# A graph-attention layer with a quantised FFN: first unit by passes behind warming products, edge work moved, FFN gates ahead of ups

## The chip, the cores and the metric

The kernel runs on one core of one Trainium2 chip. Times are device microseconds (us) for one execution. Stretches within an execution are counted from its first profiled instruction. The program uses TensorE (PE in the profile), its weight loads (PEld), VectorE (DVE), ScalarE (ACT), GpSimd (POOL) and the DMA queue of the sync engine (SP).

## The reference, cut to what matters

```python
# N = 384 rows, 1024 features, 16 heads of 64, 6144 edges of 5 types, FFN width 352
xn = layernorm(x)
q, k, v = xn @ wq.T + bq, xn @ wk.T + bk, xn @ wv.T + bv
q2, k2, v2 = q @ wiq.T + biq, k @ wik.T + bik, v @ wiv.T + biv      # then split in heads
mask = full(-inf); mask[src, dst] = softplus(edge_type_weights)[edge_type - 1]   # last edge wins
attn = softmax(q2 @ k2.T / 8 + mask)
x = x + (attn @ v2) @ wo.T + bo

y = layernorm(x)
yq = round(y / s) * s clipped to int8 range, s = sigmoid(clip_x) * max|y| / 127
h = silu(yq @ quant(w_gate).T) * (yq @ quant(w_up).T)
hq = the same activation quantisation of h with its own maximum
out = x + hq @ quant(w_down).T
```

## The kernel before

The program is written engine by engine, with semaphores set and waited for by hand. Every fp32 product of the attention layer is made of three products of 'fp32r' parts: a value is split into a high part (a rounded copy) and a low part (the value less the high part), and `three` issues hi x hi, hi x lo and lo x hi into one PSUM bank (L491, L492, L493).

**Weights.** 56 units of 128x1024 weights pass through a ring of 4 buffers: V, V2, Q, Q2, K, K2 and WO, eight units each. SP loads `raw` (L292; load u waits for both parts of unit u-4). ScalarE makes the high part (`high_part`, L817), two units ahead of the unit TensorE works on. The low part (`low_part`) is made by GpSimd for the first eight units (L389, `POOL_FIRST` = 8) and by VectorE (L1030) for most of the others. A projection unit of TensorE waits for its low part (`lo_split`) and then runs 24 products of 384 columns, k by k. ScalarE and VectorE take its result as `yT_hi` (L867) and `yT_lo` (L1094).

**Start.** x lands in three row tiles. VectorE makes the statistics (L1061), ScalarE normalises tiles 0 and 1 (L827) and VectorE tile 2 (L1050). TensorE turns each tile with 8 transposes of 128x128 (L504) into banks 2 to 7. ScalarE copies each half bank group out as `xT_hi` (L841), and VectorE makes `xT_lo` from it (L1075). The first unit waits for `xT_ready`, that is, for xT_lo. VectorE then makes `keys` (L1079) from edge rows and looks for later edges with the same key, in eight steps of `find_doubles`, each one comparison (L1106) and one reduction (L1108); step i+1 stands ahead of `yT_lo` of V unit i. V2's first unit waits for low part 8 (VectorE) and for the y parts of V.

GpSimd, after its first three low parts, makes edge cells and values (L397 to L404), then low parts 3 to 7, then adds `bo` to the rows (L412, three operations), waits for VectorE's `alive`, and scatters the edges by 48 indirect DMAs into four layers in HBM, which it reads back (L441) for the mask. VectorE first uses them at L1235.

**Tail.** After the WO products the rows are normalised again (`normed2`, L982) and turned (L763) in the order `TURN_ORDER` = (0, 3, 1, 4, 2, 5), where a piece n is a half c = n // 3 of the features of row tile m = n % 3. Ahead of piece 2 stand: `spread_scales` for both halves (L733: ones x diagonal matrices of down scales, 8 fp32 products, so that the scales stand on all partitions), three products of `keep_warm` (L728, results unused), the top of |y| turned into a row (`top_as_row`, L740), reduced by VectorE (L1335) and spread (`spread_top`, L745). Then pieces are rounded (L988, L1356) and clipped (L1347) to bf16 integers. TensorE multiplies the gate weights piece by piece (L768, three tiles t), and after piece 4 the ups of row group 0 (256 rows); pieces 2 and 5 and the ups of row group 1 (128 rows) follow. ScalarE makes sigmoids (L996), VectorE multiplies gates (L1380) and ups (L1386) for each row group, takes the largest (L1392), and the second top goes the same way as the first (L1405, L740, L1335, L745), with `keep_warm(8)` on each side. Hidden values are rounded (L1413, L1006), the down products follow (L805), VectorE scales each block by `spread` (L1423), and the sums are stored. ScalarE copies the spread scales out of PSUM (L1002).

Of the kernel before, what the change touches and what calls it, by code (L numbers as in the profile page):

```python
# [38 lines left out]
def gnn_ffn(nc, x, weights, bias_cols, bo, edge_cols, edge_rows, type_weights, clips, w_gate_up, w_down, layers, out):  # L39
# [14 lines left out]
    with ExitStack() as ctx:  # L54
# [297 lines left out]
        def _(pool):  # L352
# [40 lines left out]
            for u in range(3):  # L393
                low_part(u)
# [10 lines left out]

            for u in range(3, POOL_FIRST):
                low_part(u)
# [80 lines left out]
        def _(pe):  # L488
# [5 lines left out]

            pe.wait_ge(ident_ready, 1)
            for n in range(2 * NT):
                m, c = n // 2, n % 2
                if m < NT - 1:
                    pe.wait_ge(norm_ready, m + 1)
                else:  # L500
                    pe.wait_ge(norm_last_ready, 1)
                for j in range(4):
                    k = 4 * c + j
                    mm = pe.transpose(bank[2 + n][:, j * P:(j + 1) * P], normed[:, m, k * P:(k + 1) * P], ident[:])  # L504
                mm.then_inc(norm_turned, 1)

            def project_unit(p, i):
# [8 lines left out]
                for k in range(KT):  # L516
                    if p == V and i == 0 and k % 4 == 0:
                        pe.wait_ge(xT_ready, 2 * NT if k else 2 * NT - 1)
                    if p == Q2 and i == 0 and k > KT - RING:
# [3 lines left out]
                               k == 0, k == KT - 1)  # L523
                mm.then_inc(unit_done, 1)
# [74 lines left out]
            for i in range(KT):  # L599
# [148 lines left out]
            for n in TURN_ORDER:  # L748
                c, m = n // NT, n % NT
                if n == 2:  # L750
                    pe.wait_ge(diagonals_ready, KT)
                    spread_scales(0)
                    pe.wait_ge(var_ready, 2 * NT)
                    spread_scales(1)
                    keep_warm(3, TOP_ROW_BANKS[0])
# [16 lines left out]
            for q, n in enumerate(TURN_ORDER):  # L772
                c, m = n // NT, n % NT
                pe.wait_ge(xq_ready, q + 1)
                for t in range(IT):
# [4 lines left out]
                    if n == 2:  # L780
                        pe.wait_ge(gates_used, t + 1)
                    mm = gate_up(0, t, range(4 * c, 4 * c + 4), slice(m * P, (m + 1) * P))
                    if n in (4, 5):
                        mm.then_inc(gates_done, 1)
                if n == 4:
                    for t in range(IT):
                        if t != 1:
                            pe.wait_ge(x_rounded, len(ACT_PIECES) - (t == 0))
                        gate_up(1, t, range(KT), ROW_GROUPS[0]).then_inc(ups_done, 1)
# [3 lines left out]
            pe.wait_ge(spread_ready, 2)  # L793
            keep_warm(8, SPREAD_BANKS[1])
            top_as_row(1)
            spread_top(1)
            keep_warm(8, SPREAD_BANKS[1])
# [12 lines left out]
        def _(act):  # L810
# [182 lines left out]
            def sigmoids(g):  # L993
                for t in range(IT):
                    act.wait_ge(gates_done, IT * g + t + 1)
                    act.activation(gate_s[:, t, ROW_GROUPS[g]], bank[GATE_UP_BANKS[0][t]][:, ROW_GROUPS[g]], ACT.Sigmoid,  # L996
                                   scale=act_scale[:, 0, t:t + 1]).then_inc(gate_sigmoid, 1)

            sigmoids(0)
            for b in range(2):  # L1000
                act.wait_ge(spread_done, b + 1)
                act.activation(spread[:, b * HALF:(b + 1) * HALF], bank[SPREAD_BANKS[b]], ACT.Copy).then_inc(spread_ready, 1)  # L1002
            sigmoids(1)
# [3 lines left out]
                .then_inc(hidden_rounded, 1)  # L1007

# [5 lines left out]
        def _(dve):  # L1014
# [361 lines left out]
            def gates(g):  # L1376
                for t in range(IT):
                    gate = gate_s[:, t, ROW_GROUPS[g]]
                    dve.wait_ge(gate_sigmoid, IT * g + t + 1)
                    dve.scalar_tensor_tensor(out=gate, in0=bank[GATE_UP_BANKS[0][t]][:, ROW_GROUPS[g]],  # L1380
                                             scalar=act_scale[:, 0, t:t + 1], in1=gate, op0=ALU.mult, op1=ALU.mult)                         .then_inc(gates_used, 1)
                dve.wait_ge(gates_used, IT * (g + 1))
# [12 lines left out]
            gates(0)  # L1395
# [3 lines left out]
            gates(1)  # L1399
# [20 lines left out]
            for b in range(2 * NT):  # L1420
                s = slice(b % 2 * HALF, (b % 2 + 1) * HALF)
                dve.wait_ge(down_done, b + 1)
                dve.scalar_tensor_tensor(out=ffn_out[:, b // 2, s], in0=bank[b], scalar=top[:, 5:6], in1=spread[:, s],  # L1423
# [61 lines left out]
```

## Time and profile before

| what | value |
|---|---|
| median of 3 runs | 346.21 us (346.03 to 347.14) |
| profiled execution | 347.02 us, of which 345.0 are the span |
| busy share of the span | TensorE 94%, VectorE 75%, ScalarE 52%, GpSimd 52% |
| granted TensorE clock | 9 tenths or more in all 40 slices, mean 0.998 |
| DMA | 46.01 MB, mean 133 GB/s |

The span is the time from the first to the last profiled instruction. Records of matmuls overlap, since they are pipelined: a record of 0.34 us can be followed by the next 0.17 us later, so the pace is read from starts, not from durations. A row of a time-ordered view merges equal instructions and gives the start of the first, the time from there to the end of the last, and their count; in brackets it names the idle time before it and what ended that.

### The profile page before, as it was taken

The page shows a single profiled execution, that of the slowest core. Times are in us where ns is not written, and L with a number is a line of the kernel's source. Part 1 is how long each engine was busy: PE and PEld are TensorE (multiplying, and loading weights), DVE is VectorE, ACT ScalarE, POOL GpSimd, SP SyncE. Part 2 cuts the span into 40 slices and gives each one's busy share as a digit, 9 for nine tenths or more (in the row PEclk, how much of TensorE's full clock was granted, in tenths as well). Part 3 has the DMA queues.
Part 4 walks back from the last instruction along what each step waited for, and adds up shares of the span by engine and source line. Part 5 has one row for each costly group of instructions (what it writes and reads, how often), then busy time and mean ns, then how long its engine had stood idle before and what let it go on. Part 6 is the DMA issues. An engine that isn't in the chain of part 4 may idle for free.

```text
span 345.0 us, 5390 instructions
## 1 busy us (share of the span) xinstructions
PE 324.3 (94%) x1956; PEld 299.8 (87%) x1957; DVE 259.6 (75%) x480; ACT 179.1 (52%) x293; POOL 179.0 (52%) x179
## 2 busy tenths in 40 slices
PE   0798999999999999999999999999999999999982
PEld 0698998788999999999999998999999878889761
DVE  4899999776558576976999286877687764668686
ACT  2832553242434355654333687779789862513610
POOL 5499794776777777300088534464467850110004
PEclk9999999999999999999999999999999999999999
DMA  7767636373453645873333461430335200000004
GB/s 278 278 204 265 238 129 233 110 258 116 148 176 100 229 148 182 280 235 126 123 123 122 112 185 25 108 92 18 105 106 169 94 30 0 1 2 0 2 0 182
DMA packets 18648, 46.01 MB, mean 133 GB/s; under 512 B 4048, under 2 KB 9024, under 8 KB 18624
## 3 DMA queue, kind: packets, MB, share of 16 engines
q1 hardware_dynamic: 14320, 38.56, 34.5%
q10 hardware_dynamic: 2096, 4.72, 4.0%
q0 software_dynamic: 2208, 2.42, 2.4%
q8 instruction: 15, 0.25, 0.3%
q14 instruction: 9, 0.07, 0.1%
HBM read 38.58 MB, written 3.96 MB: 123 GB/s over the span
## 4 chain that ended last, share of the span: by engine, by line
PE 82%; DVE 8%; POOL 4%; ACT 3%; issue 1%; DMA 1%; DVEq 0%; ACTq 0%; POOLq 0%
PE psum L491 23%; PE psum L493 23%; PE psum L492 23%; PE psum L630 5%; POOL w_lo L389 2%; PE psum L595 2%; PE psum L596 2%; PE psum L768 2%; DVE ffn_out L1423 1%; DVE pT_lo L1257 1%; ACT probs L895 1%; PE psum L504 1%; DMA rows<-x_rows 1%; PE psum L572 1%; DVE probs L1117 1%
## 5 line engine op out<-in xcount | busy, mean ns | idle before, releaser
L817 ACT ACTIVATE w_hi<-raw 128x1024 fp32r<-128x1024 f32 x56 | 58.5, 1052 | 16.6 <-PE psum L493 15.6
L491 PE MATMUL psum<-xT_hi,w_hi 128*128 128x384 f32 x192 | 64.9, 338 | 2.0 <-POOL w_lo L389 1.4
L433 POOL DMA_INDIRECT layer<-staged x48 | 55.0, 1146 | 22.1 <-issue 10.9
L493 PE MATMUL psum<-xT_hi,w_lo 128*128 128x384 f32 x192 | 64.5, 336 | 0.0
L492 PE MATMUL psum<-xT_lo,w_hi 128*128 128x384 f32 x192 | 64.5, 336 | 0.0
L389 POOL TENSOR_TENSOR w_lo<-raw,w_hi 128x1024 fp32r<-128x1024 f32 x19 | 48.7, 2574 | 26.0 <-ACT w_hi L817 24.2
L1030 DVE TENSOR_TENSOR w_lo<-raw,w_hi 128x1024 fp32r<-128x1024 f32 x37 | 49.5, 1344 | 8.8 <-ACT w_hi L817 8.5
L459 POOL TENSOR_SCALAR probs<-probs,row_inv 128x384 f32<-128x384 f32 x48 | 27.3, 586 | 38.2 <-DVE row_inv L1126 38.2
L867 ACT ACTIVATE yT_hi<-psum,bias 128x384 fp32r<-128x384 f32 x24 | 14.0, 582 | 58.9 <-PE psum L493 58.9
L491 PE MATMUL psum<-yT_hi,w_hi 128*128 128x384 f32 x128 | 43.2, 337 | 0.0
L493 PE MATMUL psum<-yT_hi,w_lo 128*128 128x384 f32 x128 | 43.0, 336 | 0.0
L492 PE MATMUL psum<-yT_lo,w_hi 128*128 128x384 f32 x128 | 43.0, 336 | 0.0
L491 PEld LDWEIGHTS psum<-xT_hi,w_hi 128*128 128x128 f32 x192 | 36.1, 188 | 2.8 <-POOL w_lo L389 1.7
L492 PEld LDWEIGHTS psum<-xT_lo,w_hi 128*128 128x128 f32 x192 | 36.1, 188 | 0.0
L493 PEld LDWEIGHTS psum<-xT_hi,w_lo 128*128 128x128 f32 x192 | 36.1, 188 | 0.0
L449 POOL TENSOR_TENSOR mask<-mask,picked 128x1152 f32<-128x1152 f32 x4 | 14.4, 3611 | 33.8 <-DVE picked L1132 33.8
L895 ACT ACTIVATE probs<-probs,neg_max 128x384 f32<-128x384 f32 x48 | 29.0, 606 | 2.6 <-DVE neg_max L1117 2.2
L1117 DVE CUSTOM_DVE_ANT_0 probs<-psum,mask 128x384 f32<-128x384 f32 x48 | 24.2, 554 | 6.8 <-PE psum L596 6.4
L491 PEld LDWEIGHTS psum<-yT_hi,w_hi 128*128 128x128 f32 x128 | 24.1, 188 | 0.2
L492 PEld LDWEIGHTS psum<-yT_lo,w_hi 128*128 128x128 f32 x128 | 24.1, 188 | 0.0
L1257 DVE TENSOR_TENSOR pT_lo<-psum,pT_hi 128x1152 fp32r<-128x1152 f32 x16 | 21.6, 1353 | 3.2 <-ACT pT_hi L954 3.2
L493 PEld LDWEIGHTS psum<-yT_hi,w_lo 128*128 128x128 f32 x128 | 24.1, 188 | 0.0
(175 smaller groups left out, 695.1 us busy)
## 6 DMA issues: line engine op xcount, KB each, us to landing
raw<-weights SPq DMA_DIRECT2D x56, 512.0 KB, 3.4
ffn_raw<-w_gate_up ACTq DMA_DIRECT2D x6, 512.0 KB, 4.6
layer<-picked SPq DMA_DIRECT2D x3, 576.0 KB, 7.2
rows<-x_rows SPq DMA_DIRECT2D x3, 512.0 KB, 4.1
k_hi<-k_hi SPq DMA_DIRECT2D x16, 96.0 KB, 3.1
k_lo<-k_lo SPq DMA_DIRECT2D x16, 96.0 KB, 3.2
ffn_raw<-w_down ACTq DMA_DIRECT2D x4, 352.0 KB, 5.5
out_rows<-rows SPq DMA_DIRECT2D x5, 256.0 KB, 2.0
```

Source lines behind the costliest of these rows:

```text
L389: pool.tensor_tensor(w_lo[:, r, :], raw[r][:], w_hi[:, r, :].bitcast(F32), ALU.subtract) \
L433: pool.indirect_dma_start(layers[g], bass.IndirectOffsetOnAxis(ap=staged[b][:, 0, g:g + 1], axis=0), staged[b][:, 1, g:g + 1], None).then_ ...
L459: pool.tensor_scalar(probs[h % 2][:, m, :], probs[h % 2][:, m, :], row_inv[:, h % 2, m:m + 1], 1.0, ALU.mult, ALU.mult).then_inc(probs_rea ...
L491: pe.matmul(out_ap, a_hi, b_hi, start=first, stop=False)
L492: pe.matmul(out_ap, a_hi, b_lo, start=False, stop=False)
L493: return pe.matmul(out_ap, a_lo, b_hi, start=False, stop=last)
L630: mm = pe.transpose(bank[3 + c][:, m * P:(m + 1) * P], probs[h % 2][:, m, c * P:(c + 1) * P], ident[:])
L817: act.activation(w_hi[:, r, :], raw[r][:], ACT.Copy).then_inc(hi_split, 1)
L895: act.activation(probs[b][:, m, :], probs[b][:, m, :], ACT.Exp, bias=neg_max[:, b, m:m + 1], scale=-1.0, accum_out=row_sum[:, b, m:m + 1]) ...
L1030: dve.tensor_tensor(w_lo[:, r, :], raw[r][:], f32(w_hi[:, r, :]), ALU.subtract).then_inc(lo_split, 1)
L1117: dve.tensor_tensor_reduce(out=probs[b][:, m, :], in0=bank[m][:, 0:N], in1=mask[:, m, :], scale=-SCALE, scalar=3.0e38, op0=ALU.add, op1=AL ...
L1257: dve.tensor_tensor(pT_lo[h % 2][:], psum[:, 3:3 + NT, 0:N], f32(pT_hi[h % 2][:]), ALU.subtract) \
```

## The change

The first V unit gets a function of its own, `first_unit`. It makes the same 24 products in three passes: w_hi x xT_hi as soon as the high parts of x are there, then w_lo x xT_hi, then w_hi x xT_lo. A function `warm_up` puts 26 products of 256 columns (bf16, results unused) ahead of the transposes of row tile 0, as soon as that tile of x has landed, and 8 ahead of those of tile 1. GpSimd's edge cells stand behind its eighth low part, not behind its third. In the FFN, all gate products stand ahead of all ups; sigmoids and gate multiplications take 384 columns at once. `spread_scales(0)` stands ahead of the second top and `spread_scales(1)` behind it; `keep_warm` is 6 ahead of the first top (3 before) and gone around the second. ScalarE's second copy of the spread scales stands behind its rounding of hidden values, and VectorE waits for the copy at each output block.

```diff
@@ gpsimd
             pool.wait_ge(norm_last_ready, 1)
-            for u in range(3):
+            for u in range(POOL_FIRST):
                 low_part(u)
...
             step(pool.tensor_tensor(cell_value[:, 1, :].bitcast(F32), edge_value[:, 0, :], edge_value[:, 2, :], ALU.add))
-
-            for u in range(3, POOL_FIRST):
-                low_part(u)
@@ tensor
+            def warm_up(count):
+
+                for _ in range(count):
+                    pe.matmul(bank[0][:, 0:2 * P], ident_b[:], ones[:].bitcast(BF16), start=True, stop=True)
+
             pe.wait_ge(ident_ready, 1)
+            pe.wait_ge(x_landed[0], 16)
+            warm_up(26)
             for n in range(2 * NT):
                 m, c = n // 2, n % 2
+                if n == 2:
+                    warm_up(8)
...
-                    if p == V and i == 0 and k % 4 == 0:
-                        pe.wait_ge(xT_ready, 2 * NT if k else 2 * NT - 1)
...
+            def first_unit():
+
+                blocks = [slice(k * P, (k + 1) * P) for k in range(KT)]
+                pe.wait_ge(hi_split, 1)
+                for k in range(KT):
+                    if k % 4 == 0:
+                        pe.wait_ge(xT_hi_ready, 2 * NT if k else 2 * NT - 1)
+                    pe.matmul(bank[0][:, 0:N], w_hi[:, 0, blocks[k]], xT_hi[:, k, :], start=k == 0, stop=False)
+                pe.wait_ge(lo_split, 1)
+                for k in range(KT):
+                    pe.matmul(bank[0][:, 0:N], w_lo[:, 0, blocks[k]], xT_hi[:, k, :], start=False, stop=False)
+                pe.wait_ge(xT_ready, 2 * NT)
+                for k in range(KT):
+                    mm = pe.matmul(bank[0][:, 0:N], w_hi[:, 0, blocks[k]], xT_lo[:, k, :], start=False, stop=k == KT - 1)
+                mm.then_inc(unit_done, 1)
...
-            for i in range(KT):
+            first_unit()
+            for i in range(1, KT):
                 project_unit(V, i)
...
                 if n == 2:
-                    pe.wait_ge(diagonals_ready, KT)
-                    spread_scales(0)
-                    pe.wait_ge(var_ready, 2 * NT)
-                    spread_scales(1)
-                    keep_warm(3, TOP_ROW_BANKS[0])
+                    keep_warm(6, TOP_ROW_BANKS[0])
                     top_as_row(0)
                     spread_top(0)
...
-                    if n == 2:
-                        pe.wait_ge(gates_used, t + 1)
                     mm = gate_up(0, t, range(4 * c, 4 * c + 4), slice(m * P, (m + 1) * P))
-                    if n in (4, 5):
+                    if n == 5:
                         mm.then_inc(gates_done, 1)
-                if n == 4:
-                    for t in range(IT):
-                        if t != 1:
-                            pe.wait_ge(x_rounded, len(ACT_PIECES) - (t == 0))
-                        gate_up(1, t, range(KT), ROW_GROUPS[0]).then_inc(ups_done, 1)
+            for t in range(IT):
+                gate_up(1, t, range(KT), ROW_GROUPS[0]).then_inc(ups_done, 1)
             for t in range(IT):
                 pe.wait_ge(ups_used, t + 1)
                 gate_up(1, t, range(KT), ROW_GROUPS[1]).then_inc(ups_done, 1)
-            pe.wait_ge(spread_ready, 2)
-            keep_warm(8, SPREAD_BANKS[1])
+            pe.wait_ge(diagonals_ready, KT)
+            spread_scales(0)
             top_as_row(1)
             spread_top(1)
-            keep_warm(8, SPREAD_BANKS[1])
+            spread_scales(1)
@@ scalar: sigmoids of 384 columns for t in range(IT), then
+            take_spread(0)
 
             act.wait_ge(quant_ready, 2)
             act.activation(hidden_i[:, :, P:2 * P], hidden[:, :, P:2 * P], ACT.Identity, scale=top[:, 7:8]) \
                 .then_inc(hidden_rounded, 1)
+            take_spread(1)
@@ vector: gates of 384 columns for t in range(IT), then
-            gates(0)
             for t in range(IT):
                 ups(0, t)
             largest(10, 0, slice(0, IT))
-            gates(1)
             ups(1, 0)
...
                 dve.wait_ge(down_done, b + 1)
+                dve.wait_ge(spread_ready, b % 2 + 1)
```

## Rows read from the trace of the kernel before

**Rows 1.** The page's chain that ended last, by engine, share of the span

```profile
PE 82%; DVE 8%; POOL 4%; ACT 3%; issue 1%; DMA 1%; DVEq 0%; ACTq 0%; POOLq 0%
```

**Rows 2.** Time-ordered views of the start: start us, us to end, instruction

```profile
4.09 0.69 DVE L1061 BATCH_NORM_STATS2 stats<-rows 128x6 f32<-128x512 f32 x1 [4.09 <-DMA rows<-x_rows]
...
9.57 1.94 PE L504 MATMUL psum<-ident,normed 128*128 128x128 f32 x8 [9.57 <-ACT normed L827]
...
11.78 1.05 ACT L841 ACTIVATE xT_hi<-psum 128x512 fp32r<-128x512 f32 x2
11.93 3.67 PE L504 MATMUL psum<-ident,normed 128*128 128x128 f32 x16 [0.42 <-ACT normed L827]
12.38 2.01 DVE L1075 TENSOR_TENSOR xT_lo<-psum,xT_hi 128x512 fp32r<-128x512 f32 x3
...
16.13 2.00 ACT L817 ACTIVATE w_hi<-raw 128x1024 fp32r<-128x1024 f32 x2
16.25 0.41 PE L491 MATMUL psum<-xT_hi,w_hi 128*128 128x384 f32 x1 [0.65 <-DVE xT_lo L1075]
```

**Rows 3.** GpSimd and VectorE in order of time, 17 to 54 us

```profile
17.26 5.74 POOL L389 TENSOR_TENSOR w_lo<-raw,w_hi 128x1024 fp32r<-128x1024 f32 x2 [2.56 <-ACT w_hi L817]
17.37 3.37 DVE L1106 TENSOR_TENSOR same<-keys 128x1016 bf16<-128x1016 f32 x1
...
22.95 1.29 POOL L397 CAST edge_f<-edge_i 128x144 f32<-128x144 int32 x1
...
25.76 1.21 DVE L1106 TENSOR_TENSOR same<-keys 128x1016 bf16<-128x1016 f32 x1
25.96 1.30 POOL L402 TENSOR_SCALAR edge_cell<-edge_cell,spare_cell 128x48 f32<-128x48 f32 x1
...
27.94 9.05 POOL L389 TENSOR_TENSOR w_lo<-raw,w_hi 128x1024 fp32r<-128x1024 f32 x3
28.13 0.61 DVE L1094 SCALAR_TENSOR_TENSOR yT_lo<-psum,bias,yT_hi 128x384 fp32r<-128x384 f32 x1
...
44.00 9.07 POOL L412 TENSOR_TENSOR rows<-rows,bo_all 128x1024 f32<-128x1024 f32 x3
```

**Rows 4.** TensorE at unit 3 and at V2's start; ScalarE's high part 6

```profile
30.37 0.44 PE L491 MATMUL psum<-xT_hi,w_hi 128*128 128x384 f32 x1 [1.40 <-POOL w_lo L389]
...
37.18 1.04 ACT L817 ACTIVATE w_hi<-raw 128x1024 fp32r<-128x1024 f32 x1
...
51.52 0.50 PE L491 MATMUL psum<-w_hi,yT_hi 128*128 128x512 f32 x1
```

**Rows 5.** Reading back the scattered layers, and their first use

```profile
139.33 1.50 POOL L441 DMA_DIRECT2D picked<-layer  x2
...
161.67 1.35 DVE L1235 TENSOR_TENSOR picked<-picked 128x1152 f32<-128x1152 f32 x1
```

**Rows 6.** Time-ordered views of the tail, engine by engine

```profile
315.95 1.91 PE L763 MATMUL psum<-ident,normed 128*128 128x128 f32 x16
317.69 1.95 PE L733 MATMUL psum<-diagonals,ones 128*128 128x128 f32 x16
318.73 0.17 DVE L1330 TENSOR_REDUCE top<-extremes 128x1 f32<-128x14 f32 x1
320.28 0.28 DVE L1335 TENSOR_REDUCE top<-psum 1x1 f32<-1x128 f32 x1 [1.31 <-PE psum L740]
322.55 8.15 PE L768 MATMUL psum<-xqT,gate_upT 128*128 128x128 bf16 x120 [0.33 <-DVE xqT L1347]
325.06 1.20 ACT L996 ACTIVATE gate_s<-psum,act_scale 128x256 f32<-128x256 f32 x3 [1.16 <-PE psum L768]
325.64 1.27 DVE L1380 SCALAR_TENSOR_TENSOR gate_s<-psum,act_scale,gate_s 128x256 f32<-128x256 f32 x3 [1.08 <-ACT gate_s L996]
...
329.52 0.86 DVE L1380 SCALAR_TENSOR_TENSOR gate_s<-psum,act_scale,gate_s 128x128 f32<-128x128 f32 x3
...
335.04 3.86 PE L805 MATMUL psum<-downT,hqT 128*128 128x512 bf16 x17 [0.18 <-DVE hqT L1347]
```

More of the change, by code:

```diff
@@ L991, in _, with take_spread @@
             act.wait_ge(gate_scale_ready, 1)
[L993 to L1000, printed above, removed]
+            for t in range(IT):
+                act.wait_ge(gates_done, t + 1)
+                act.activation(gate_s[:, t, :], bank[GATE_UP_BANKS[0][t]][:, 0:N], ACT.Sigmoid,
+                               scale=act_scale[:, 0, t:t + 1]).then_inc(gate_sigmoid, 1)
+            def take_spread(b):
                 act.wait_ge(spread_done, b + 1)
                 act.activation(spread[:, b * HALF:(b + 1) * HALF], bank[SPREAD_BANKS[b]], ACT.Copy).then_inc(spread_ready, 1)
-            sigmoids(1)
+            take_spread(0)
             act.wait_ge(quant_ready, 2)
@@ L1374, in _ @@
             dve.wait_ge(gate_scale_ready, 1)
[L1376 to L1382, printed above, removed]
+            for t in range(IT):
+                gate = gate_s[:, t, :]
+                dve.wait_ge(gate_sigmoid, t + 1)
+                dve.scalar_tensor_tensor(out=gate, in0=bank[GATE_UP_BANKS[0][t]][:, 0:N], scalar=act_scale[:, 0, t:t + 1],
+                                         in1=gate, op0=ALU.mult, op1=ALU.mult).then_inc(gates_used, 1)
+            dve.wait_ge(gates_used, IT)
             def ups(g, t):
```

## The prediction

> **What bounds the kernel now.** I read the page's chain that ended last first: TensorE holds 82% of it [rows 1]. So time is won only where TensorE stands still, or where another engine ends the chain. There are two such places, the first 31 us and the last 30 us. The start is read from the time-ordered rows of each engine. TensorE's first projection product starts at 16.25, behind transposes whose pace is about 0.22 us (16 in 3.67) [rows 2]. From there a unit (24 products of 384 columns) follows a unit until unit 3, which comes at 30.37 after 1.40 us of idle time that w_lo on GpSimd ended [rows 4]. GpSimd was late because it worked on edge cells from 22.95 to 27.94, ahead of low part 3 [rows 3]. Between 30.37 and the first V2 product at 51.52 TensorE runs five units: 21.15, or 4.16 a unit once about 0.35 for the first product's longer record and two small products is taken off [rows 4].
>
> In the tail VectorE waits 1.31 for the top row, then 1.08 for the first sigmoid [rows 6]; after that it is busy nearly without a break up to the last store. TensorE's order matters there only as far as it delays those two waits.
>
> **Start, on TensorE.** 26 products of 256 columns start when the first rows have landed, 4.09, when VectorE's statistics start [rows 2]. At the slow pace of the transposes (two passes of 128 columns in 0.22) one product costs 0.22, so they end by 9.8 at the latest, and the first transposes start on normed rows at 9.57 [rows 2]: at most 0.3 us of delay, and hidden, because ScalarE evicts nothing before 11.78 [rows 2]. In the tail the same form runs in half that time: 16 transposes from 315.95 are followed by the next kind at 317.69 [rows 6], 0.11 each. The granted clock prints full speed all along, yet a factor of two in one form is that of the clock's two levels, 1.2 and 2.4 GHz. I take it that the warming lifts it before 11.9, which is over 7 us of near-continuous work; the unwarmed transposes and what follows took about 6.7 to reach the fast pace at 16.25.
>
> With the transposes at 0.11, ScalarE's evictions are the bound: two took 1.05 from 11.78 [rows 2], so 0.5 apart: the fifth is done at 11.78+4×0.5+0.6=14.4, the sixth at 14.9. The first unit needs only the high parts now and starts at 14.5 instead of 16.25 (−1.8). Its second pass (15.9) needs low part 0, done at 14.7, the third (17.2) the last xT_lo, done at about 16.4 (the three VectorE rows at 0.66 each [rows 2], six in a row from 12.38). Unit 3 would start at 14.5+3×4.16=27.0 and V2 at 51.52−3.4=48.1, if all low parts are in time. That is the whole gain on offer at the start: 3.4.
>
> **Start, on GpSimd and VectorE.** These two are coupled. find_doubles' comparison takes 1.21 alone but took 3.37 from 17.37, while low part 1 ran from 17.26; GpSimd's two low parts then took 5.74, not 2×2.37 [rows 3]. All the rows fit one rule: a GpSimd operation of 2.4 and a VectorE operation with two SBUF inputs exclude each other, the later one ending about 1.08 (VectorE) or 2.26 (GpSimd) after the earlier. yT_lo, with one input in PSUM, ran its 0.61 beside low part 3 unhindered.
>
> I walk it forward. High part 1 ends at 15.8; low part 1 runs 15.9 to 18.3. The keys step (two SBUF inputs) is ready at 16.4 and so waits: done 18.5. Low 2 to 20.7, find 0 to 21.8, low 3 to 24.1, find 1 to 25.2, low 4 to 27.4, find 2 to 28.5, low 5 (high part at 28.8) to 31.2, find 3 to 32.3, find 4 to 35.2, low 6 (high part at 34.8, which is 37.18+1.04 less 3.4 [rows 4]) to 37.5, find 5 to 38.6, low 7 to 40.8, find 6 to 41.9. Units 1 to 7 start at 18.7, 22.8, 27.0, 31.1, 35.3, 39.5, 43.6: every low part is there, the closest by 0.4 (low 1) and 1.9 (low 6).
>
> Behind low 7 comes what is moved: the cast waits for find 6, and from there the rows repeat the pattern of before exactly. There the cast issued at 22.95 ended at 24.24, behind find 1; the next comparison issued at 25.76, before L402 at 25.96, which waited for it, and the next GpSimd operation came at 27.94, ahead of VectorE's next at 28.13 [rows 3]. GpSimd wins by 0.19. Now the operation in 27.94's place is the first addition of bo to rows (3 in 9.07, 2.37 alone), and the one in 28.13's place is VectorE's low part 8, with which it does collide. Find 7 ends at 44.8; the addition takes 45.8 to 48.1; low part 8 ends 48.1+1.1=49.2. V2 can't start before 49.3: 1.2 of the 3.4 are given back, **2.2** stay. Before, the same additions ran from 44.00 [rows 3], and TensorE came only at 51.52. Later low parts 9 to 11 collide with additions 2 and 3 as before, but a V2 unit of 4.2 covers 2.4+1.1.
>
> What waits further behind the moved work: the edge scatter starts after "alive", by this walk at the same absolute time within 0.5 of before. Its last read issue is at 139.3 to 140.8 and lands some 8 later; VectorE first needs it at 161.67 [rows 5], now 159.5: over 10 us of slack. SP's queue only moves earlier: load 5 needs low part 1 (18.3 for 19.6), the four clearing transfers and load 6 follow; load 6 is needed at 33.8. These loads are covered. From V2 to the end of attention TensorE hardly waits, and all else is timed relative to it, so the gain is carried.
>
> **Tail.** Taken out ahead of the top row: 8 fp32 products, 16 records in 1.95 [rows 6], about 1.8. Added: 3 more warming products of 384 columns, 0.17 each, 0.5. TensorE would be free at 318.7 (shifts left aside), but the top is ready at 318.73+0.17=318.9 and thus decides: the row is reduced at 319.3 instead of 320.28, −1.0. The first gate product moves from 322.55 to 321.55. But now sigmoids wait for all 72 gate products (0.057 each at the pace of 120 in 8.15, of which 24 have 256 columns): tile 0's last product at 321.55+3.65=325.2, sigmoid at 325.45, later than 325.06 before. One of 384 columns takes 0.6, so VectorE starts at 326.1, not 325.64: +0.46. It saves three of its instructions: 3×0.53 for 384 columns instead of 1.27+0.86 [rows 6], −0.5; and the 0.18 it stood idle for the third up product. Sum −0.2. Ups are there: the third of group 0 at 325.7+3×0.88=328.3, needed at 328.8. The spreads: 4 products (0.9) fit behind the ups; the other 4 after the second top end about 334.1, ahead of the down products at 334.6; the copy of the second half ends at 335.0, and VectorE takes its second output block only after the second group of three down products, about 336. They cost nothing; without that cover up to 0.9. The second warming groups are dropped, at no cost while TensorE keeps its pace (it did over the 1.40 of idle time before unit 3 [rows 4]).
>
> Sum: −2.2−0.2=−2.4. The profiled execution took 347.02 (span 345.0), so 344.6; it lies 0.8 above the median, so against 346.21 I expect **343.8**.
>
> **The keys step, weighed.** No row shows a VectorE operation of this kind against GpSimd. From below its wait costs nothing (as yT_lo), from above what is left of low part 1, 1.9 (as find_doubles). It is nearer to find_doubles, with both inputs in SBUF, so I take the wait. The Trainium skill, "SBUF — State Buffer", section "Who interferes with whom", says that a VectorE instruction with two SBUF inputs contends with a GpSimd instruction that reads SBUF, and that the one issued later fully blocks. By that rule 343.8 stands; by the other reading it would be about 342.4; this trace's comparison (3.37 for 1.21) agrees for its own kind [rows 3].
>
> **Rivals.** (a) *The full gain.* If keys don't wait, find_doubles runs some 2 us ahead: find 7 ends by 42.3, low part 8 at 44.7, ahead of the additions, and V2 starts at 48.1. The same comes out if VectorE wins the race at 46 us, decided by 0.19. −3.4−0.2: 342.6. Chance 0.3. (b) *The clock isn't lifted.* Then transposes stay at 0.22, the unit starts at 15.5, keys aren't blocked, and V2 comes near 48.9: −2.6−0.2, 343.4, or if its first products run slowly some 344.5. Chance 0.1. (c) *Hardly any change*: the coupling costs another 1.4 to 2.4, at low part 1 or at V2, or the tail's sigmoid wait half of it: 345.2 to 346.2. Chance 0.1. (d) *Slower*: TensorE falls to the slow pace in the tail, since both warming groups of 8 are gone. The down products, 17 in 3.86, would take twice that, some 3.9 more: 343.8+3.9=347.7. Against it is that nothing slowed over 1.40 of idle time; the idle stretch would be 330.8 to 332.2, then short ones. It decides once the pace falls before 334. Chance 0.08. My own case: 0.42.
>
> Range: 342.2 (the full gain, with 0.4 for the tail's smaller terms) to 345.4 (the coupling's extra 1.5 on mine). A change of 0.3% (1.04 us) is what a measurement can tell. Faster by more: own case, (a), (b) and some of (c), 0.84; within: 0.08; slower: 0.08.
>
> **What would show it.** Transposes at 0.11 from 11.9; first projection product at 14.5; no idle time before unit 3; keys and find 0 ending at 18.5 and 21.8; low part 8 ending near 49.2 and V2 at 49.3; the first gate sigmoid 0.4 later than before against the wo end, top row two 0.2 earlier. Wrong if the coupling delays any low part of units 1 to 7, if the additions lose the race, or if the down products' pace changes.

## The result

The changed kernel took 344.29 us, the median of five executions (344.21 to 345.14), against 346.22 for the kernel before in the same session. The ratio is 0.9944, with a 95% interval of 0.9928 to 0.9959: 1.93 us or 0.56% faster. The forecast was 343.8 (342.2 to 345.4), so the median lies in the range, 0.5 above the point.

The profiled execution took 345.14, span 343.3. The other four have spans of 342.5 (three) and 342.6. That difference of 0.8 is one of the two things I got wrong, and it can be seen in the trace: TensorE's clock fell near the end. An execution without such a fall I call undisturbed.

The page's span line, its clock line and its chain come first. The clock line gives the granted clock in 40 slices, in tenths. The chain answers to [rows 1].

```profile
span 343.3 us, 5429 instructions
...
PEclk9999999999999999999999999999999999999988
...
PE 73%; DVE 19%; ACT 4%; issue 2%; DMA 1%; DVEq 0%; ACTq 0%
```

TensorE holds less of the chain than before (73% for 82%) and VectorE more (19% for 8%): the chain now runs through VectorE from xT_lo to V2. The last two slices at 8 are the first hint of a clock that fell near the end.

Next the start, from the time-ordered views of all engines, as in [rows 2] and [rows 3]: start, duration, instruction, and in brackets the idle time before it.

```profile
4.21 4.61 PE L495 MATMUL psum<-ones,ident_b 128*128 128x256 bf16 x26 [4.21 <-DMA rows<-x_rows]
9.48 1.09 PE L510 MATMUL psum<-ident,normed 128*128 128x128 f32 x8 [0.67 <-ACT normed L839]
...
11.93 1.97 PE L510 MATMUL psum<-ident,normed 128*128 128x128 f32 x16 [0.48 <-ACT normed L839]
12.39 3.68 DVE L1087 TENSOR_TENSOR xT_lo<-psum,xT_hi 128x512 fp32r<-128x512 f32 x6 [0.15 <-ACT xT_hi L853]
14.44 1.63 PE L537 MATMUL psum<-xT_hi,w_hi 128*128 128x384 f32 x8 [0.54 <-ACT xT_hi L853]
15.80 8.23 POOL L389 TENSOR_TENSOR w_lo<-raw,w_hi 128x1024 fp32r<-128x1024 f32 x3 [1.09 <-ACT w_hi L829]
15.99 2.44 DVE L1091 SCALAR_TENSOR_TENSOR keys<-key_parts 128x192 f32<-128x192 int32 x1
18.57 3.19 DVE L1118 TENSOR_TENSOR same<-keys 128x1016 bf16<-128x1016 f32 x1
18.67 0.34 PE L488 MATMUL psum<-xT_hi,w_hi 128*128 128x384 f32 x1
```

The fast pace is there from the first transposes on (8 in 1.09 instead of 1.94). The next 16 take 1.97 instead of 3.67, and the first projection product starts at 14.44 (forecast 14.5). The keys step is blocked until 18.43 (forecast 18.5), the first comparison ends at 21.76 (21.8), and unit 1 starts at 18.67 (18.7). There is no idle time before unit 3, where 1.40 stood [rows 4].

The same views from 40 to 50 us show where the wait went:

```profile
43.74 1.30 POOL L402 TENSOR_SCALAR edge_cell<-edge_cell,spare_cell 128x48 f32<-128x48 f32 x1
45.73 9.06 POOL L409 TENSOR_TENSOR rows<-rows,bo_all 128x1024 f32<-128x1024 f32 x3
45.91 3.29 DVE L1042 TENSOR_TENSOR w_lo<-raw,w_hi 128x1024 fp32r<-128x1024 f32 x1
...
49.26 0.50 PE L488 MATMUL psum<-w_hi,yT_hi 128*128 128x512 f32 x1 [1.16 <-DVE w_lo L1042]
```

GpSimd's first addition of bo begins at 45.73, VectorE's low part 8 is issued 0.18 later and takes 3.29 instead of 1.21. TensorE stands idle for 1.16 and starts V2 at 49.26, against 51.52 in [rows 4]: 2.26 earlier. In the second trace of this kernel (further down) GpSimd wins the same race by 0.19, 45.90 to 46.09.

The slack behind the moved edge work, which answers to [rows 5]: the two last read issues start at 139.97, 0.64 later than before (forecast: within 0.5), and VectorE's first use comes at 159.41 without waiting.

```profile
139.97 1.50 POOL L438 DMA_DIRECT2D picked<-layer  x2
...
159.41 1.35 DVE L1247 TENSOR_TENSOR picked<-picked 128x1152 f32<-128x1152 f32 x1
```

The tail, which answers to [rows 6]:

```profile
313.69 1.91 PE L780 MATMUL psum<-ident,normed 128*128 128x128 f32 x16
315.43 1.14 PE L749 MATMUL psum<-gate_upT 128*128 128x384 bf16 x6
316.47 0.17 DVE L1342 TENSOR_REDUCE top<-extremes 128x1 f32<-128x14 f32 x1
317.00 0.28 DVE L1347 TENSOR_REDUCE top<-psum 1x1 f32<-1x128 f32 x1 [0.29 <-PE psum L761]
323.12 1.52 ACT L1007 ACTIVATE gate_s<-psum,act_scale 128x384 f32<-128x384 f32 x3 [2.49 <-PE psum L785]
323.81 1.67 DVE L1391 SCALAR_TENSOR_TENSOR gate_s<-psum,act_scale,gate_s 128x384 f32<-128x384 f32 x3 [2.53 <-ACT gate_s L1007]
329.74 0.16 DVE L1414 TENSOR_REDUCE top<-top 128x1 f32<-128x6 f32 x1
329.95 0.27 PE L761 MATMUL psum<-ident,top 128*1 128x128 f32 x1 [1.29 <-DVE top L1414]
...
332.73 5.08 PE L817 MATMUL psum<-downT,hqT 128*128 128x512 bf16 x17 [0.55 <-DVE hqT L1359]
333.83 0.75 DVE L1433 SCALAR_TENSOR_TENSOR ffn_out<-psum,top,spread 128x512 f32<-128x512 f32 x1 [0.65 <-PE psum L817]
335.11 3.51 DVE L1433 SCALAR_TENSOR_TENSOR ffn_out<-psum,top,spread 128x512 f32<-128x512 f32 x5 [0.53 <-PE psum L817]
```

The transposes behind the output projection come 2.26 earlier, so the start's gain arrives whole. Counted from them, the first row of the top is reduced after 3.31 instead of 4.33 (1.02 less; forecast 1.0), and the first sigmoid starts after 9.43 instead of 9.11 (0.32 more; forecast 0.39). But the down products, 17 in 3.86 before, take 5.08, and VectorE waits 0.65 and 0.53 for them. (There are 18 of them; rows with 17 lack the record of the first, and at full pace 18 take 4.08.) The windows of that stretch show why: the stretch in us, its length, busy time and instructions of TensorE, weight loads, VectorE, ScalarE and GpSimd, then the granted clock, the DMA share and GB/s.

```profile
328.66:329.95 1.29, 0.00 (x0) 0.00 (x1) 1.13 (x5) 0.60 (x1) 0.00 (x0) 1.00 0.00 0
329.95:331.80 1.85, 1.48 (x11) 1.27 (x11) 1.00 (x4) 0.34 (x1) 0.00 (x0) 1.00 0.00 0
331.85:332.70 0.85, 0.33 (x2) 0.16 (x3) 0.81 (x4) 0.71 (x2) 0.00 (x0) 0.50 0.07 19
332.73:335.10 2.37, 2.37 (x6) 0.91 (x6) 1.17 (x3) 0.08 (x1) 0.44 (x1) 0.50 0.00 0
335.20:337.80 2.60, 2.60 (x12) 0.97 (x10) 2.56 (x4) 0.00 (x0) 2.59 (x3) 1.00 0.27 101
```

The granted clock is 1.00, which is 2.4 GHz, up to about 331.80, then 0.50, which is 1.2 GHz, up to about 335.2. At 0.50 six recorded down products take 2.37; in the last row twelve stand in 2.60, the first of which began ahead of it.

### The profile page after: what moved, and what is told of

Its sections match the earlier page's. It is cut to its first block, busy times and chain, and to the rows that moved or that the text cites. A ratio compares the mean times of both kernels' runs of the same rounds, so it can differ in the third digit from the quotient of the medians.

```text
span 343.3 us, 5429 instructions
## 1 busy us (share of the span) xinstructions
PE 326.7 (95%) x1977; PEld 300.8 (88%) x1978; DVE 260.2 (76%) x477; ACT 178.2 (52%) x290; POOL 178.5 (52%) x179
## 4 chain that ended last, share of the span: by engine, by line
PE 73%; DVE 19%; ACT 4%; issue 2%; DMA 1%; DVEq 0%; ACTq 0%
PE psum L488 21%; PE psum L489 21%; PE psum L490 21%; DVE same L1118 4%; PE psum L651 4%; DVE overridden L1120 2%; PE psum L615 2%; PE psum L616 2%; ACT probs L907 2%; DVE pT_lo L1269 1%; PE psum L785 1%; DVE xT_lo L1087 1%; DVE w_lo L1042 1%; DMA rows<-x_rows 1%; DVE probs L1129 1%
## 5 line engine op out<-in xcount | busy, mean ns | idle before, releaser
L430 POOL DMA_INDIRECT layer<-staged x48 | 52.3, 1090 | 22.5 <-issue 11.5
L389 POOL TENSOR_TENSOR w_lo<-raw,w_hi 128x1024 fp32r<-128x1024 f32 x19 | 47.9, 2530 | 29.0 <-ACT w_hi L829 26.7
L488 PE MATMUL psum<-xT_hi,w_hi 128*128 128x384 f32 x184 | 62.0, 337 | 0.0
L490 PE MATMUL psum<-xT_hi,w_lo 128*128 128x384 f32 x184 | 61.8, 336 | 0.0
L489 PE MATMUL psum<-xT_lo,w_hi 128*128 128x384 f32 x184 | 61.8, 336 | 0.0
L1042 DVE TENSOR_TENSOR w_lo<-raw,w_hi 128x1024 fp32r<-128x1024 f32 x37 | 52.2, 1417 | 8.7 <-ACT w_hi L829 8.4
L489 PEld LDWEIGHTS psum<-xT_lo,w_hi 128*128 128x128 f32 x184 | 34.6, 188 | 0.0
L488 PEld LDWEIGHTS psum<-xT_hi,w_hi 128*128 128x128 f32 x184 | 34.6, 188 | 0.0
L490 PEld LDWEIGHTS psum<-xT_hi,w_lo 128*128 128x128 f32 x184 | 34.6, 188 | 0.0
L446 POOL TENSOR_TENSOR mask<-mask,picked 128x1152 f32<-128x1152 f32 x4 | 14.5, 3614 | 30.8 <-DVE picked L1144 30.8
```

The lines of the kernel that those rows point to most:

```text
L389: pool.tensor_tensor(w_lo[:, r, :], raw[r][:], w_hi[:, r, :].bitcast(F32), ALU.subtract) \
L430: pool.indirect_dma_start(layers[g], bass.IndirectOffsetOnAxis(ap=staged[b][:, 0, g:g + 1], axis=0), staged[b][:, 1, g:g + 1], None).then_ ...
L446: pool.tensor_tensor(mask[:], mask[:], picked[j % 2][:], ALU.add).then_inc(picked_used, 1)
L488: pe.matmul(out_ap, a_hi, b_hi, start=first, stop=False)
L489: pe.matmul(out_ap, a_hi, b_lo, start=False, stop=False)
L490: return pe.matmul(out_ap, a_lo, b_hi, start=False, stop=last)
```

## The experiments

Each kernel below computes all of the reference. The kernel before had medians of 346.54, 346.51 and 346.37 in the three sessions. Spans of single executions are given where they tell more than a median.

### The start alone

The kernel before, with the start of the change and the old tail:

```
-            for u in range(3):
+            for u in range(POOL_FIRST):
                 low_part(u)
...
-            for u in range(3, POOL_FIRST):
-                low_part(u)
...
+            pe.wait_ge(x_landed[0], 16)
+            warm_up(26)
...
+                if n == 2:
+                    warm_up(8)
...
-            for i in range(KT):
+            first_unit()
+            for i in range(1, KT):
                 project_unit(V, i)
```

> The kernel before with only the start of the change (warming products, first unit by passes, edge cells behind low part 7); its tail is the old one. Theory: all of the start's 2.2 us arrive at the end, since TensorE hardly waits in between, and the old tail keeps TensorE's clock up: 346.2 - 2.2 = 344.0, V2's first product near 49.3, down products 17 in about 3.9. Rival: part of the start's gain is given back on the way and the new tail brought the rest: 344.6 or more.

It took 344.56, ratio 0.9946 (0.9933 to 0.9959). All five spans are 342.8 to 342.9: 2.1 to 2.2 below the profiled 345.0. V2 starts at 49.35 behind the same wait, and the down products run at full pace:

```profile
49.35 0.50 PE L488 MATMUL psum<-w_hi,yT_hi 128*128 128x512 f32 x1 [1.17 <-DVE w_lo L1051]
...
332.62 4.08 PE L826 MATMUL psum<-downT,hqT 128*128 128x512 bf16 x18
```

So the start is nearly the whole gain. The time is 0.56 above the 344.0 that I expected and near the 344.6 of the rival, by which part of the start's gain is lost on the way. The trace speaks against that: the transposes behind the output projection start at 313.76, 2.19 earlier than in the kernel before. The 344.0 was reckoned from 346.2 while the kernel before had 346.54 when timed beside this one, and the executions of before spread over 1.1. The kernel before, in the same session, spread over spans of 344.0 to 345.1; this one spreads over 0.1.

### The tail alone

The kernel before, with the tail of the change (its order of gates and ups too, which is not repeated here) and the old start:

```
-                    spread_scales(0)
-                    spread_scales(1)
-                    keep_warm(3, TOP_ROW_BANKS[0])
+                    keep_warm(6, TOP_ROW_BANKS[0])
...
-            keep_warm(8, SPREAD_BANKS[1])
+            spread_scales(0)
             top_as_row(1)
             spread_top(1)
-            keep_warm(8, SPREAD_BANKS[1])
+            spread_scales(1)
```

> The kernel before with only the new tail (gates ahead of ups, spreads around the second top, no warming products there). Theory: the order of the work is worth 0.2 to 0.25, and the slow clock over the first down products takes 0.8 back, so 346.2 + 0.6 = 346.8 if the clock falls as in the changed kernel, 346.0 if it doesn't. Rival: the new tail by itself is a gain of 0.5 or more (345.7 or less).

It took 346.93, ratio 1.0014 (1.0001 to 1.0027): by itself the tail gains nothing. Its twelve executions fall into two groups. Seven took 346.04 to 346.95 (spans 344.1 to 345.0, the spread of the kernel before), and five 347.77 to 348.00 (spans 345.8 to 346.1), all five with a mean granted clock of 0.991 or 0.992 where the others have 0.994 to 0.998. The profiled one is of the second group:

```profile
335.04 4.88 PE L796 MATMUL psum<-downT,hqT 128*128 128x512 bf16 x18
```

So the slow down products belong to the tail's edit and not to the start's. I had expected 346.8 with the fall; the five lie 1.0 to 1.2 above that.

### The changed kernel once more

The changed kernel, unedited, to see how often its clock falls.

> The changed kernel again, unedited, beside the others. Theory: each execution falls into one of two cases by its mean granted clock: 0.996 or more, span near 342.5; 0.993 or less, where the clock fell around the down products, span near 343.3 or above. Rival: the one execution of 343.3 seen so far was chance of another kind, and clock and span don't go together.

It took 345.24, ratio 0.9957 (0.9942 to 0.9971). Two of the six executions have spans of 342.6, four have 343.4 to 343.8; the profiled one is of the four. With the first session that makes eleven executions: six at 342.5 to 342.6 and five at 343.3 to 343.8. Both traces of this kernel are of long ones, and in both the clock is at 0.50 ahead of the down products and back at 1.00 at about 335.2. The row below spans this stretch in the second. The mean clock doesn't separate the two cases as cleanly as I expected: one execution of 343.7 has 0.994.

```profile
331.90:335.30 3.40, 3.04 (x10) 1.41 (x10) 2.15 (x6) 0.97 (x2) 0.45 (x1) 0.51 0.00 0
```

The median of the changed kernel thus depends on how many executions in a session have the fall: 344.29 with one in five, 345.24 with four in six.

### The warming products of the tail put back

```
             spread_scales(0)
+            keep_warm(8, SPREAD_BANKS[1])
             top_as_row(1)
             spread_top(1)
             spread_scales(1)
+            keep_warm(4, TOP_BANKS[0])
```

> The changed kernel with 8 warming products again ahead of the second top's row and 4 behind the second half of the spreads, in stretches in which TensorE stood idle. Theory: the granted clock stays at 2.4 GHz over the down products (17 in about 3.9 instead of 5.08), VectorE doesn't wait for them (1.2 us in the changed kernel), and the time falls by 0.8 from 344.3 to 343.5. Rival: the clock's fall has to do with something else, or VectorE's chain ends the kernel anyway: 344.3 and down products as slow as before the edit.

It took 344.61, ratio 0.9947 (0.9934 to 0.9960). All five spans are 342.7 to 342.9, none has the fall, and the window of that stretch shows a granted clock of 1.00:

```profile
331.80:337.50 5.70, 4.72 (x24) 2.05 (x21) 5.38 (x12) 0.78 (x2) 3.37 (x3) 1.00 0.12 46
```

TensorE's rows in order of time show the last warming products and the down products:

```profile
331.80 0.81 PE L749 MATMUL psum<-gate_upT 128*128 128x384 bf16 x4
332.45 4.07 PE L819 MATMUL psum<-downT,hqT 128*128 128x512 bf16 x18
```

The absence of these products is what lets the clock fall. Over all kernels here, 32 of the 64 executions with the new tail and without them are long, judged by their spans, and all six traces of long ones show the fall; of the 20 executions with products at these places at most one is. Whether the eight or the few behind them matter was not run apart. I had expected 343.5; it is 1.1 more. The median of 344.29 holds only one execution with the fall, so there was nothing to win against it, and the last four products end just where the down products could begin: the spans are 0.2 to 0.4 above the undisturbed 342.5 of the changed kernel. With two instead of four the down products start without that delay (further down).

### The old order of the first unit

```
+                    if p == V and i == 0 and k % 4 == 0:
+                        pe.wait_ge(xT_ready, 2 * NT if k else 2 * NT - 1)
...
-            first_unit()
-            for i in range(1, KT):
+            for i in range(KT):
                 project_unit(V, i)
```

> The changed kernel with the first unit in the old order (three products for each k, waiting for xT_lo). Theory: xT_lo's fifth part is done at about 15.3 and the sixth at 16.0, so the unit starts at 15.4 and ends 1.0 later than in the changed kernel; high part 6, which follows unit 3, comes 1.0 later and with it find 5 and low part 8: V2 at about 50, +0.8. Rival: the low-part chain alone sets V2, and the passes are worth nothing: V2 at 49.3, +0.

It took 345.91, ratio 0.9985 (0.9975 to 0.9996). Its twelve executions are again in two groups, 345.37 to 345.57 (spans 343.6 to 343.8) and 346.25 to 346.72. The first unit waits for xT_lo, everything behind is 1.1 later, and V2 with it:

```profile
15.50 0.42 PE L488 MATMUL psum<-xT_hi,w_hi 128*128 128x384 f32 x1 [1.72 <-DVE xT_lo L1088]
...
50.34 0.50 PE L488 MATMUL psum<-w_hi,yT_hi 128*128 128x512 f32 x1 [1.17 <-DVE w_lo L1043]
```

The passes are worth 1.1 (343.6 against 342.5). The wait at V2 is the same 1.17: it doesn't absorb a later start, since high parts come later too and carry the low parts with them (high part 6 starts at 34.76 for 33.69). I had expected 0.8.

The traced execution is a short one, and so it shows the tail without the fall. The windows are those of the changed kernel, 1.08 later:

```profile
331.03:332.88 1.85, 1.48 (x11) 1.27 (x11) 1.01 (x4) 0.35 (x1) 0.00 (x0) 1.00 0.03 9
333.63:337.49 3.86, 3.85 (x17) 1.56 (x16) 3.81 (x7) 0.14 (x1) 2.39 (x2) 1.00 0.06 24
```

Ahead of the first row TensorE stands idle for 1.29, as in the changed kernel, and in it there is the same work, 1.48 of 1.85. Yet the clock stays at 1.00 and the down products take 3.86.

### The start without warming products

```
-            pe.wait_ge(x_landed[0], 16)
-            warm_up(26)
...
-                if n == 2:
-                    warm_up(8)
```

> The changed kernel without its two groups of warming products at the start. Theory: transposes at 0.22, first unit at 15.5 instead of 14.44, keys step ahead of low part 1 and so not blocked; low part 8 then ends sooner against the units, V2 at 48.9 instead of 49.26, so the warming is worth nothing or less (-0.3 without it), but executions spread by up to 1 us, as those of before do, since the first unit's pace depends on when the clock rises. Rival: the warming carries the start's gain, and without it V2 starts 1 us later (50.3).

It took 344.48, ratio 0.9940 (0.9927 to 0.9952). The transposes take 16 in 3.08 and the first unit starts 1.09 later, at 15.53. But now the keys step comes when GpSimd is between two low parts and takes 0.35, the comparisons run ahead, and low part 8 meets no addition:

```profile
12.11 3.08 PE L506 MATMUL psum<-ident,normed 128*128 128x128 f32 x16 [0.42 <-ACT normed L835]
...
15.53 1.62 PE L533 MATMUL psum<-xT_hi,w_hi 128*128 128x384 f32 x8 [0.34 <-ACT xT_hi L849]
...
16.62 0.35 DVE L1087 SCALAR_TENSOR_TENSOR keys<-key_parts 128x192 f32<-128x192 int32 x1
...
44.50 1.22 DVE L1038 TENSOR_TENSOR w_lo<-raw,w_hi 128x1024 fp32r<-128x1024 f32 x1
...
49.12 0.50 PE L488 MATMUL psum<-w_hi,yT_hi 128*128 128x512 f32 x1
```

V2 starts 0.14 earlier than with the warming. The 1.1 us that the faster transposes give is all lost again at V2. That is rival (b)'s mechanism, made on purpose: V2 at 49.1, where I had put 48.9. The spread of up to 1 us that I expected of the unwarmed start did not come: four spans are 342.6 to 342.8, and the profiled one of 343.3 has the fall in the tail.

### The edge work back behind the third low part

```
-            for u in range(POOL_FIRST):
+            for u in range(3):
                 low_part(u)
...
+            for u in range(3, POOL_FIRST):
+                low_part(u)
```

> The changed kernel with the edge cells back behind the third low part. Theory (the same alternation of GpSimd and VectorE): the cast waits for find 0 (21.8), the edge work collides with find 1 and ends near 25.2, low part 3 near 27.5, so TensorE waits 0.5 to 0.6 before unit 3 (27.0); the additions of bo then run earlier and the sum of what low part 8 meets is smaller: V2 at 48.7 to 49.3, so moving the edge work is worth 0 to -0.6, nothing like the 1.4 of idle time that it was in the kernel before. Rival: the move is what gave the start's gain; without it V2 starts at 50.7 or later.

It took 345.78, ratio 0.9973 (0.9962 to 0.9983), with nine of twelve executions at spans of 343.6 to 344.0 (the traced one with the fall) and three at 342.7 to 343.0. TensorE waits twice:

```profile
28.05 0.44 PE L491 MATMUL psum<-xT_hi,w_hi 128*128 128x384 f32 x1 [0.91 <-POOL w_lo L389]
...
49.54 0.50 PE L491 MATMUL psum<-w_hi,yT_hi 128*128 128x512 f32 x1 [0.28 <-DVE w_lo L1045]
```

The move removes 0.91 at unit 3 and adds 0.9 at V2 (1.16 for 0.28). V2 is 0.28 earlier for it and the undisturbed spans 0.2 to 0.5 shorter: a small gain for a move of 1.40 us of idle time [rows 4]. I had expected a wait of 0.5 to 0.6 before unit 3 and V2 at 48.7 to 49.3, so that the move would be worth nothing or less. The wait was longer and V2 later.

### The additions of bo made to wait for low part 8

```
             pool.wait_ge(bo_landed, 16)
+            pool.wait_ge(lo_split, POOL_FIRST + 1)
```

> The changed kernel, with GpSimd's additions of bo waiting until VectorE's low part 8 is done. Theory: low part 8 takes 1.2 instead of 3.3 (45.9 to 47.1), the V units run out at 48.0 and V2 starts at 48.1 without the 1.16 of idle time; 344.3 - 1.15 = 343.1. Rival: low parts 9 to 11 collide with the later additions and TensorE waits at V2's second or third unit for as long: 344.3.

It took 343.81, ratio 0.9926 (0.9912 to 0.9941). Three executions have spans of 341.3 to 341.6 and three 342.1 to 342.6, the latter with a mean clock of 0.991 to 0.993; the traced one, 342.1, has the fall in the tail. Low part 8 takes 1.22 and V2 starts without a wait:

```profile
45.90 1.22 DVE L1043 TENSOR_TENSOR w_lo<-raw,w_hi 128x1024 fp32r<-128x1024 f32 x1
...
48.01 0.50 PE L489 MATMUL psum<-w_hi,yT_hi 128*128 128x512 f32 x1
```

Between undisturbed executions that is about 1.0 less. No V2 unit waits for a low part in this trace, so the rival, a wait for low parts 9 to 11, did not come either. The collision at 45.9 is the 1.2 that I had given back.

### GpSimd made to wait for the keys step

```
-            for u in range(POOL_FIRST):
+            low_part(0)
+            pool.wait_ge(compared, 1)
+            for u in range(1, POOL_FIRST):
                 low_part(u)
```

> The changed kernel, in which GpSimd's low part 1 waits until VectorE's keys step is done (one wait more, nothing else). Theory: keys take 0.35 instead of 2.44, low part 1 ends at 18.8 instead of 18.2, unit 1 waits 0.15 to 0.3, find 7 ends about 2 us sooner, low part 8 goes ahead of the additions and takes 1.2: V2 at 48.2 to 48.4, spans 1.0 below those of the changed kernel. Rival: the late keys are not what made the chain late; low part 8 still collides and V2 stays near 49.3, or later by what unit 1 waits.

It took 344.07, ratio 0.9932 (0.9916 to 0.9948); the undisturbed spans are 341.7 to 341.8, the others 342.5 to 342.6. One wait of GpSimd at 16 us lets the keys step through in 0.35, and 30 us later low part 8 meets no addition:

```profile
16.06 0.35 DVE L1093 SCALAR_TENSOR_TENSOR keys<-key_parts 128x192 f32<-128x192 int32 x1
...
44.12 1.21 DVE L1044 TENSOR_TENSOR w_lo<-raw,w_hi 128x1024 fp32r<-128x1024 f32 x1
...
48.45 0.50 PE L490 MATMUL psum<-w_hi,yT_hi 128*128 128x512 f32 x1
```

Low part 1 is late by some 0.3 for unit 1 (18.99 for 18.67), so 0.8 is gained and not 1.2. This is the condition of rival (a), made on purpose: whether the keys step waits decides the start's gain.

### Both mended

The two places can be mended together with a warmed tail. First the additions' wait with eight and two warming products:

```
+            pool.wait_ge(lo_split, POOL_FIRST + 1)
...
+            keep_warm(8, SPREAD_BANKS[1])
             top_as_row(1)
             spread_top(1)
             spread_scales(1)
+            keep_warm(2, TOP_BANKS[0])
```

> The changed kernel with GpSimd's additions behind low part 8, 8 warming products ahead of the second top's row, and 2 (not 4) behind the spreads' second half. Theory: V2 starts at 48.0 and the clock stays up, and the down products no longer start 0.2 late behind the warming ones: span 341.3, every execution within 0.3 of it, time 343.2 (3.2 below before). Rival: 8 and 2 don't keep the clock up, and the executions spread over 1.3 as those with the additions moved alone do.

It took 343.52, ratio 0.9917 (0.9904 to 0.9930), spans 341.3 to 341.7 and once 342.1, for which I have no trace and no explanation. It is the fastest median of all, 3.0 below the kernel before in its session, and 0.3 above the 343.2 that I expected. The clock stays at 1.00 and the down products take their old 3.86:

```profile
331.40:335.40 4.00, 3.86 (x17) 1.55 (x16) 3.95 (x7) 0.20 (x1) 2.47 (x3) 1.00 0.08 30
```

In order of time, TensorE's row of the down products:

```profile
331.47 3.86 PE L820 MATMUL psum<-downT,hqT 128*128 128x512 bf16 x17 [0.17 <-DVE hqT L1362]
```

Then the keys' wait with the same warming:

> The same with 8 and 2 warming products around the second top. Theory: like the kernel with the additions moved and these products: span 341.3 to 341.7, time 343.2 to 343.5, in nearly every execution. Rival: the wait at unit 1 costs 0.3 more than moving the additions does, 341.8.

It took 343.61, ratio 0.9915 (0.9900 to 0.9929), spans 341.5 to 341.8. The two versions can't be told apart.

## Why the prediction was right, and where it failed

**The start was right, step by step.** From 14.44 for the first product to 49.26 for V2 no point of the walk is off by more than 0.1. The rule behind it (an operation of GpSimd and one of VectorE with two SBUF inputs exclude each other) decided the time at two places, and held at both: the keys step took 2.44 instead of 0.35, low part 8 3.29 instead of 1.21. The Trainium skill, "SBUF — State Buffer", section "Who interferes with whom", says the same, and this trace agrees for the kind that I had no row for. The parts were then taken out or mended one by one: the passes are worth 1.1, the moved edge work 0.3 and the warming nothing, and the collision cost 0.8 to 1.2. The three parts taken out one at a time come to 1.2 of the 2.26 by which V2 is earlier; they don't add up, and no run takes out two.

**The race at 46 us** went the way that I had walked it, by 0.18 and 0.19 in the two traces (forecast 0.19). That the edge work moved so far gained only 0.3 is the same mechanism: GpSimd and VectorE form one chain, and idle time taken out at unit 3 came back at V2.

**The tail's order was right.** From the transposes behind the output projection to the last reduction ahead of the second top row it takes 16.05 (313.69 to 329.74) and took 16.27 before (315.95 to 332.22): 0.22 less, forecast 0.2. Undisturbed, the span is 342.5, which is 2.5 under the profiled 345.0; the forecast was 2.4. From the start of these transposes to the end of the span the old tail takes 29.0 to 29.1 (the kernel before and the start alone), the new one without the fall 28.8 and 28.9 (the old order of the first unit and the keys step first), and with the fall 29.5 to 29.9 (six traces). So the new order is worth 0.2, and a fall takes back 0.6 to 1.1.

**What failed first** is the step "The second warming groups are dropped, at no cost while TensorE keeps its pace". It does not always keep it. I had taken the 1.40 us of idle time before unit 3 as evidence, but TensorE worked solidly on both sides of that. In the tail the 1.29 of idle time is followed by 1.85 us with 1.48 of work in small products and 0.85 with 0.33, whereas in the kernel before TensorE is busy for all of the 4.0 us from 327.5 to 331.5 and for 2.56 of the next 3.40. The clock fell in 5 of 11 executions (two of them traced, the others judged by their spans), and these spans are 0.7 to 1.3 longer. That is rival (d)'s mechanism, far more often than my chance of 0.08 and at a price far below its 3.9: I had charged half pace for all 17 down products, but the clock was back at 335.2, after six recorded ones, so they took 1.22 more. The way to weigh it would have been two numbers: how likely, and how long at half pace.

**What failed second** is the last step, "it lies 0.8 above the median, so against 346.21 I expect 343.8". It takes for granted that whatever made the profiled execution of before long stays in the changed kernel. It does not: all four undisturbed spans of the changed kernel in the first session are 342.5 to 342.6, those of each kernel with a changed start and a warmed or old tail lie within 0.1 to 0.4 of each other save the one of 342.1, while the kernel before spreads from 344.0 to 345.2, and so does the kernel with the old start and the new tail, even with a mean clock of 0.994 and above. The sum of −2.4 holds against the upper end of that spread; against the median it is 1.9 to 2.0 (346.54 to 344.56 for the start alone). What varies in the old start is not shown. It was traced twice, in the kernel before and with the new tail, and the two agree within 0.1 (first product at 16.25 and 16.34, unit 3 at 30.37 and 30.46); neither was a short execution. That the transposes at the slow pace catch the clock's rise now earlier and now later was my guess, but the kernel with the unwarmed start and the passes spreads by 0.2 save its profiled one with the tail's fall. The undisturbed spans without the passes and without the edge move spread by 0.2 and 0.3. So none of the three parts alone is what removes the spread, and its cause stays open.

Two figures of the prediction don't follow from its own terms: the reading in which the keys step does not wait gives 342.6, as rival (a) has it, and not 342.4, and 343.8 with 1.5 more is 345.3 and not 345.4. Neither enters the 343.8.

The first error costs 0 to 1.3 in an execution and the second some 0.5 in the median. In the first session only the second shows in the median, which is why 344.29 lies 0.5 above 343.8.

## What to carry to other kernels

When an edit removes idle time of one engine, walk every engine that is coupled to it up to the next point where they meet: here one blocked step of 0.35 us at 16 us decided a wait of 1.2 us at 48 us, and one added wait on GpSimd won 0.8 us, while the whole warming of the start won nothing. Products that only keep TensorE busy are part of the design where the real work is thin; take them away only with a figure for how often and for how long the pace then falls. And when a profiled execution lies off its median, ask what made it so, and whether the edit touches that, ahead of carrying the difference over.

## What was not expected of the hardware

The granted clock fell to half without any long idle time: the longest gap was 1.29 us, shorter than the 1.40 before unit 3 [rows 4], after which nothing slowed. What differs is the thin work behind the gap. It is not enough by itself: the kernel with the old order of the first unit has the same gap and the same thin work, and its clock stays at 1.00. The Trainium skill, "TensorE: Matmul & The Clock Gate", section "What's actually happening", says that the clock is set by how busy the engine has been recently; the changed kernel's trace agrees in that the fall came in a thin stretch. That the same program shows the fall in 5 of 11 executions says that the fall also hangs on something beside the program.

The mean granted clock of an execution is only a rough sign of such a fall. The cold-start kernel has 0.993 in all five executions, with spans of 342.6 to 342.8 in four of them and 343.3 in one, and the first of the two mended versions has a span of 341.3 at 0.994.
